# Turned q from SBUF to SBUF in four transfers a head, in a multi-query attention and feed-forward kernel on eight cores

## The edit

A turned head goes from q_turns straight to qT32, both in SBUF, in four transfers that each take 32 partitions to 128; q_kept in DRAM is gone. Partition 4a+j of the result holds what was dimension 32j+a, so the keys (k32), and q where TensorE transposes it, are written in the same order. Both heads' scaling moves from steps 2 and 3 to steps 1 and 2. The turns move from steps 3 and 4, ahead of p_lo, to steps 2 and 3, behind it. The copy to qT_hi moves ahead of the exponentials of step 4 for the first head, and from step 5 to step 6 for the second; the second head's qT_lo moves from step 6 to step 7. ScalarE's casts of feed-forward weights move from step 1 to step 3.

```diff
--- before.py
+++ after.py
@@ -56,7 +56,7 @@
 
 
     AT_Q, AT_DEN_ODD, AT_Y_ODD, AT_DEN_EVEN, AT_Y_EVEN = 0, 1, 2, 3, 6
-    AT_SCALE, AT_TURN, AT_MOVED, AT_QT = (2, 3), (3, 4), (4, 5), (5, 6)
+    AT_SCALE, AT_TURN, AT_MOVED, AT_QT = (1, 2), (2, 3), (4, 6), (5, 7)
 
     x_v = x.rearrange("(g p t) d -> g p t d", p=P, t=PT)
     wq_v = w_q.rearrange("(c p) (k n) -> k p c n", p=P, k=PAIRS)
@@ -115,7 +115,6 @@
 
         q_turns = sb("q_turns", [P, 2, OWN], F32)
         qT32 = sb("qT32", [P, 2, OWN], F32)
-        q_kept = [nc.dram_tensor(f"q_kept{hd}", [P, OWN], F32).ap() for hd in range(2)]
 
         wi8 = [sb(f"wi8_{s}", [P, C, INTER], I8) for s in ("gate", "up")]
         wd8 = sb("wd8", [P, KO, D], I8)
@@ -163,8 +162,7 @@
         qt_mm, qt_hi, qt_lo = map(sem, ("qt_mm", "qt_hi", "qt_lo"))
         q_scaled, q_turned = map(sem, ("q_scaled", "q_turned"))
         qt_moved = [sem(f"qt_moved{hd}") for hd in range(2)]
-        qt_kept = [sem(f"qt_kept{hd}") for hd in range(2)]
-        MOVED = 16
+        MOVED = 16 * QUADS
         s_mm, p_done, p_lo_done, pv_mm = map(sem, ("s_mm", "p_done", "p_lo_done", "pv_mm"))
         half_done, half_folded = map(sem, ("half_done", "half_folded"))
         a_done, p_summed = map(sem, ("a_done", "p_summed"))
@@ -314,10 +312,8 @@
                 if k >= 2:
                     sp.wait_ge(qt_lo, 2 * (k - 1) + hd + 1)
                 for i in range(QUADS):
-                    sp.dma_start(q_kept[hd].rearrange("(j a) (i n) -> i a j n", a=B, i=QUADS)[i],
-                                 q_turns[i * B:(i + 1) * B, hd, :].rearrange("a (j n) -> a j n", j=QUADS)).then_inc(qt_kept[hd], 16)
-                sp.wait_ge(qt_kept[hd], 16 * QUADS * k)
-                sp.dma_start(qT32[:, hd, :], q_kept[hd]).then_inc(qt_moved[hd], 16)
+                    sp.dma_start(qT32[:, hd, i * P:(i + 1) * P],
+                                 q_turns[i * B:(i + 1) * B, hd, :].rearrange("a (j n) -> a j n", j=QUADS)).then_inc(qt_moved[hd], 16)
 
             wq_load(2)
             wo_load(2)
@@ -440,10 +436,15 @@
                     act.wait_ge(q_turned, 2 * (k - 1))
                 for hd in range(1 if k else 2):
                     act.activation(q_units(q_sq, k, hd), q_units(ps, k, hd), ACT.Square).then_inc(q_squared, 1)
-                act.activation(q32[:, :], ps[:, :], ACT.Copy).then_inc(q_copied, 1)
+                if by_pe(k):
+                    act.activation(q32[:, :].rearrange("p (u a j) -> p u j a", a=B, j=QUADS),
+                                   ps[:, :].rearrange("p (u j a) -> p u j a", a=B, j=QUADS), ACT.Copy).then_inc(q_copied, 1)
+                else:
+                    act.activation(q32[:, :], ps[:, :], ACT.Copy).then_inc(q_copied, 1)
 
             def q_scale(k, hd):
                 act.wait_ge(q_rnorm, q_step(k))
+                act.wait_ge(q_copied, k + 1)
                 for t in range(HT):
                     u = 2 * t + hd
                     ins = act.activation(q32[:, u * DH:(u + 1) * DH], q32[:, u * DH:(u + 1) * DH], ACT.Copy, scale=rnorm[:, u:u + 1])
@@ -509,16 +510,18 @@
                         out_split(2 * k)
                     if s == AT_Q:
                         q_evac(k + 1, ps_aux)
+                    if s == AT_MOVED[0]:
+                        qt_moved_evac(k + 1, 0)
                     exps(n)
                     if s in AT_SCALE:
                         q_scale(k + 1, AT_SCALE.index(s))
-                    if s in AT_MOVED:
-                        qt_moved_evac(k + 1, AT_MOVED.index(s))
+                    if s == AT_MOVED[1]:
+                        qt_moved_evac(k + 1, 1)
                     if s == 5:
                         wo_split(k + 1)
                     if k == 1 and s == 1:
                         act.wait_ge(f_loaded, 16 * F_DMAS)
-                    if k >= 1 and s in (1, 7) and 2 * (k - 1) + s // 6 < F_CASTS:
+                    if k >= 1 and s in (3, 7) and 2 * (k - 1) + s // 6 < F_CASTS:
                         cast(2 * (k - 1) + s // 6)
             k, n = PAIRS - 2, LAST - UH
             out_split(2 * k - 1)
@@ -601,9 +604,9 @@
 
                 dve.wait_ge(k_rnorm, i + 1)
                 dve.wait_ge(v_hi, i + 1)
-                kv = ps[:, :].rearrange("p (t n) -> p t n", n=2 * DH)
-                nc.vector.tensor_tensor(k32[:, half(i), :], kv[:, :, 0:DH],
-                                        k_rnorms[:, half(i)].unsqueeze(2).broadcast_to((P, HT, DH)), ALU.mult).then_inc(k_normed, 1)
+                k = ps[:, :].rearrange("p (t s j a) -> p t s j a", s=2, j=QUADS, a=B)[:, :, 0]
+                nc.vector.tensor_tensor(k32[:, half(i), :].rearrange("p t (a j) -> p t j a", j=QUADS), k,
+                                        k_rnorms[:, half(i)].unsqueeze(2).unsqueeze(3).broadcast_to((P, HT, QUADS, B)), ALU.mult).then_inc(k_normed, 1)
 
             def v_split(i, ps):
                 dve.wait_ge(v_hi, i + 1)
@@ -753,8 +756,6 @@
                         y_add(2 * k - 1)
                     if s == UH:
                         out_split(2 * k)
-                    if s in AT_TURN:
-                        q_turn(k + 1, AT_TURN.index(s))
                     if s in AT_QT:
                         qt_moved_split(k + 1, AT_QT.index(s))
                     if s == AT_DEN_EVEN:
@@ -762,6 +763,8 @@
                     if s == AT_Y_EVEN:
                         y_add(2 * k)
                     p_split(n)
+                    if s in AT_TURN:
+                        q_turn(k + 1, AT_TURN.index(s))
                     if s == 0:
                         sum_unit(2 * k, 2)
                     if s == 1:
```

## The program it belongs to

```python
# x (4, 1024, 256); 16 query heads of 128, one shared head of keys and values
xn = _layernorm(x, g_norm)
q = xn @ Wq
k, v = split(xn @ Wkv)
q = q.reshape(B, N, HEADS, DIM_HEAD).transpose(0, 2, 1, 3) * SCALE
q, k = _l2norm(q) * sqrt(SCALE), _l2norm(k) * sqrt(SCALE)
attn = softmax(einsum('bhid,bjd->bhij', q, k))
out = einsum('bhij,bjd->bhid', attn, v)
x = _layernorm(x + _layernorm(out @ Wout, g_out))
# feed-forward, int8 weights: gate, up, silu, down
x = _layernorm(x + ffn(x))
```

## The kernel as it stood

| | before |
|---|---|
| time, median of 3 (lowest to highest) | 308.51 us (307.77 to 308.64) |
| the profiled execution, its own time | 308.71 us |
| its span on the slowest core | 306.9 us |
| TensorE busy | 282.6 us (92%) |
| VectorE busy | 268.2 us (87%) |
| ScalarE busy | 202.6 us (66%) |
| p_lo on VectorE, mean of 60 | 1,214 ns |
| p and p_hi on ScalarE, mean of 60 each | 1,026 ns |
| sum_a on VectorE, mean of 26 | 1,217 ns |
| q_kept<-q_turns, issue to landing, median of 48 | 1.8 us |
| qT<-q_kept, issue to landing, median of 12 | 2.6 us |

### Profiler output for the unedited kernel

One profiled execution on the slowest core, in us unless ns is written; L12 is line 12 of the kernel. 1 busy time (PEld: TensorE's weight loads), 2 busy tenths in 40 slices (PEclk: granted clock), 3 DMA queues, 4 the chain that ended last, 5 costly groups with the idle time before them and its releaser, 6 DMA issues.

```text
span 306.9 us, 4565 instructions; the slowest of 8 cores (300.4 to 306.9 us)
## 1 busy us (share of the span) xinstructions
PE 282.6 (92%) x1649; PEld 243.2 (79%) x1649; DVE 268.2 (87%) x431; ACT 202.6 (66%) x298; POOL 33.4 (11%) x57
## 2 busy tenths in 40 slices
PE   6988997999899989998999789998999999999991
PEld 4877875888688868876887578876899998989891
DVE  4886997979898989898989887898989998989795
ACT  2467894688688868886696567776767664434560
POOL 2361200020002000200020000100010000401122
PEclk9999998999999999999999979999999999999997
DMA  5760213100402040204020401022000000000011
GB/s 141 201 130 11 68 37 103 46 22 14 117 7 70 11 107 22 68 9 112 18 69 0 104 35 35 2 61 76 0 4 0 2 0 3 0 2 0 2 35 34
DMA packets 18663, 13.68 MB, mean 45 GB/s; under 512 B 4816, under 2 KB 16592, under 8 KB 18640
## 3 DMA queue, kind: packets, MB, share of 16 engines
q1 hardware_dynamic: 18368, 13.38, 16.5%
q10 hardware_dynamic: 272, 0.00, 0.0%
HBM read 9.71 MB, written 3.67 MB: 44 GB/s over the span
## 4 chain that ended last, share of the span: by engine, by line
DVE 35%; PE 31%; issue 10%; ACT 10%; DMA 8%; POOL 2%; SPq 2%; POOLq 0%; DVEq 0%; ACTq 0%
DVE p_lo L653 8%; PE ps_s L1055 7%; PE ps_out L1079 6%; DVE sum_a L664 5%; PE ps_aux L1029 5%; DMA qT<-q_kept 4%; DVE acc_y L696 4%; PE ps_aux L1098 4%; PE ps_s L1172 3%; ACT p L472 3%; ACT p_hi L473 3%; DMA q_kept<-q_turns 3%; DVE den L683 2%; SPq L317 2%; DVE q_turns L631 2%
## 5 line engine op out<-in xcount | busy, mean ns | idle before, releaser
L653 DVE TENSOR_TENSOR p_lo<-p,p_hi 128x1024 fp32r<-128x1024 f32 x60 | 72.7, 1214 | 17.7 <-ACT p_hi L473 17.5
L472 ACT ACTIVATE p<-ps_s 128x1024 f32<-128x1024 f32 x60 | 61.6, 1026 | 25.2 <-PE ps_s L1055 25.1
L1055 PE MATMUL ps_s<-qT_lo,kT_hi 128*128 128x512 f32 (+1 forms) x152 | 56.1, 369 | 10.5 <-DVE qT_lo L635 10.5
L473 ACT ACTIVATE p_hi<-ps_s 128x1024 fp32r<-128x1024 f32 x60 | 61.6, 1026 | 0.0
L1055 PE MATMUL ps_s<-qT_hi,kT_hi 128*128 128x512 f32 (+1 forms) x152 | 55.4, 364 | 0.0
L1055 PE MATMUL ps_s<-qT_hi,kT_lo 128*128 128x512 f32 (+1 forms) x152 | 55.2, 363 | 0.0
L1079 PE MATMUL ps_out<-p_hi,v_lo 128*128 128x512 f32 (+1 forms) x136 | 51.4, 378 | 0.0
L1079 PE MATMUL ps_out<-p_lo,v_hi 128*128 128x512 f32 (+1 forms) x136 | 50.1, 369 | 0.0
L1079 PE MATMUL ps_out<-p_hi,v_hi 128*128 128x512 f32 (+1 forms) x136 | 49.9, 367 | 0.0
L1055 PEld LDWEIGHTS ps_s<-qT_lo,kT_hi 128*128 128x128 f32 x152 | 29.1, 191 | 17.8 <-DVE qT_lo L635 13.1
L1055 PEld LDWEIGHTS ps_s<-qT_hi,kT_hi 128*128 128x128 f32 x152 | 29.1, 191 | 4.6
(11 more groups left out here) (167 smaller groups left out, 578.2 us busy)
## 6 DMA issues: line engine op xcount, KB each, us to landing
q_kept<-q_turns SPq DMA_DIRECT2D x48, 64.0 KB, 1.8
qT<-q_kept SPq DMA_DIRECT2D x12, 256.0 KB, 2.6
wq_raw<-in_L_attn_Wq_dram SPq DMA_DIRECT2D x8, 256.0 KB, 3.6
wo_raw<-in_L_attn_Wout_dram SPq DMA_DIRECT2D x8, 256.0 KB, 2.9
x_own<-in_L_attn_x_dram SPq DMA_DIRECT2D x2, 256.0 KB, 4.3
x_other<-in_L_attn_x_dram SPq DMA_DIRECT2D x2, 256.0 KB, 3.3
out_dram<-y SPq DMA_DIRECT2D x4, 128.0 KB, 1.7
wkv_raw<-in_L_attn_Wkv_dram SPq DMA_DIRECT2D x1, 256.0 KB, 5.3
```

The costliest lines, as they stand in the source:

```text
L472: act.activation(p32[n % NB][:, :], ps_s[n % 2][:, :], ACT.Exp, scale=SCALE)
L473: act.activation(p_hi[n % NB][:, :], ps_s[n % 2][:, :], ACT.Exp, scale=SCALE).then_inc(p_done, 1)
L653: nc.vector.tensor_tensor(p_lo[n % NB][:, :], p32[n % NB][:, :], p_hi[n % NB][:, :], ALU.subtract).then_inc(p_lo_done, 1)
L1055: ins = pe.matmul(ps_s[n % 2][:, j * (W // per):(j + 1) * (W // per)], kT[a][:, (j0 + j) * P:(j0 + j + 1) * P], qT[k % 2][w][:, hd, q], st ...
```

## Forecast, written ahead of the run

It took the loop from VectorE's turn through SyncE's transfer and the split into qT_lo to TensorE's scores as the bound. About +8 us less 4 us on the kernel before gave 312.3 us, 8 times in 10 between 304 and 317.

## Measured

Run time went up by 7.2%.

The changed kernel takes 330.22 us (329.71 to 331.39, 4 runs) against 308.28 us (307.77 to 308.64, 4 runs) before: ratio 1.072, interval 1.068 to 1.075, so 21.9 us slower. The prediction had the side right, but its 312.3 us and its range up to 317 were far too low.

A forecast was written before the change was run, and what follows sets the result against it.

The forecast's parts named there:

- The change makes the kernel slower, through this copy.: First head's qT_hi copy ahead of step 4's exponentials: ScalarE idles until the head lands; slower by over 0.3% given 0.57.
- qT_lo comes 1.6 us later a pair, five or six pairs, about +8 us.: Middle head pairs: exponentials, p_lo and sum_a follow the waiting copy, so qT_lo ends about 114.9, 1.6 us later; +8 us.
- Little of the 2.76 us can be won: Transfer back from DRAM, 2.76 us, is removed, but VectorE's own queue between turn and qT_lo leaves little to win.
- the 4 us taken off for pairs whose transfer landed late: Pairs with a late second transfer regain some 1 us each, the second head's copy having a step more; 4 us off.
- The other side, 302 us,: SBUF transfers land about 1.5 us earlier than DRAM ones, TensorE's 9.2 us waits mostly go: 302 us; faster given 0.32.

## Looking back

### Why the prediction named the right cause and missed the time

**The main cause.** Moving the first head's copy to qT_hi ahead of step 4's exponentials costs 26.4 us; with that copy alone put back the changed kernel takes 303.78 us instead of 330.22. ScalarE's queue is in order: it sits idle some 2.8 us a pair (16.7 us in six) for a transfer that lands 4.0 us after the turn, and the exponentials, p_lo and sum_a queue up behind that wait ahead of qT_lo, which TensorE needs. The same move in the kernel before, with nothing else changed, cost 35.4 us. It is the place that costs, not ScalarE's idle time as such: with the new route and every step in its old place ScalarE waited 12.7 us for transfers and the kernel took 303.96 us.

**"The change makes the kernel slower, through this copy."** Right, and the path through exponentials, p_lo and sum_a was named as measured.

**"qT_lo comes 1.6 us later a pair, five or six pairs, about +8 us."** Right in mechanism, too small in size. The forecast put qT_lo 8.9 us after the turn; it came after 9.5. It had taken the new transfers at the price of those to DRAM, so that the head would be in SBUF 3.2 us after the turn, and it was there after 4.0: each took 0.59 us to issue instead of 0.43 and 2.1 us to land instead of 1.8. Against the 7.1 us that the same kernel has with the copy put back, the chain is 2.4 us longer in each of six pairs: 14.9 us, measured with the clock held up.

**The term that was missing: the clock.** The sum priced a longer wait of TensorE only by its length. After about 3.9 us with next to no matmuls the granted clock fell from 1.00 to 0.65 and 0.60, so the next eighteen matmuls took 4.6 us instead of 3.1, and 5.5 us behind two of the six waits. With eleven matmuls of no use put into each wait, the clock stayed at 1.00 and the kernel took 318.70 us: the clock's part is 11.5 of the 26.4 us. This is the step that failed most, a term put at nothing: it is 11.5 of the 17.9 us between the 312.3 forecast and the 330.2 measured, and the mis-sized chain is most of the rest. The profile of before had a warning: behind its longest wait of this kind, 2.8 us, the grant was 0.50 for the next 2.8 us, and that pair took 33.6 us instead of 30.8.

**"Little of the 2.76 us can be won", and the 4 us taken off for pairs whose transfer landed late.** The first is right: with the new route and every step in its old place the kernel takes 4.8 us less than before, but the first two pairs measured gained 0.2 us each, since VectorE's own queue takes some 7.1 us from the turn to qT_lo. The 4 us is right in size and in where it lies, in pairs where the way through DRAM was late, but not in its reason. The forecast won it by copying the second head a step later; the 4.8 us came with that copy in its old place (303.96 us), and the whole change with only the first head's copy put back takes the same 303.78 us, so this hit is in part luck. The sum was then 26.4 - 4.8 = 21.6 us, against 21.9 measured.

**The other side, 302 us,** needed transfers that land about 1.5 us sooner than those to DRAM. They landed 0.3 us later. But it is nearly the time that the route gives when nothing stands waiting for it: 303.96 us with the old steps, 303.78 us with the new ones and the copy put back. The scaling and the turns a step earlier did nothing that can be seen.

### What to carry to other kernels

A consumer of a transfer belongs in an in-order engine's queue behind the work that can be done meanwhile; put ahead of it, a saved transfer becomes a wait of every engine downstream. When a change lengthens TensorE's idle stretch in a loop that repeats, read the granted clock in windows behind the longest such wait of the old profile, and price its fall beside the wait itself. To tell the two apart, fill the wait with matmuls whose results are overwritten.

### What the runs showed of the hardware

- In the kernel before, an idle stretch of TensorE of 1.3 us (112.0 to 113.3) left the clock at 1.00 behind it, and a wait of 2.79 us brought it to 0.50; in the changed kernel 3.9 us of next to no matmuls brought it to 0.65 and 0.60. With eleven matmuls of 512 columns issued into each wait it stayed at 1.00.
- The length of the wait alone did not set the loss. In the changed kernel, behind a wait of 3.67 us all eighteen matmuls ran at the lower clock (5.5 us); behind one of 3.69 us the second to fourth still took 0.39 us each, as at the full clock, and the eighteen 4.6 us.
- A 64 KB transfer from SBUF, in pieces of 512 bytes, landed in SBUF after 2.1 us and in DRAM after 1.8 us (medians of 48), and took 0.59 us to issue against 0.43. The Trainium skill, DMA: Bandwidth & Descriptors, "Anatomy of one DMA — SWDGE (gpsimd) path", where it takes apart the fixed time of a transfer that GpSimd issues, holds the confirmation of a write to be heaviest for HBM. Here SyncE issues them, and no such difference shows in the whole time to landing; the confirmation by itself was not measured. Why the transfer into SBUF takes longer to issue and to land was not tried.
- The transfers into SBUF were steadier on the slowest core: 2.1 to 2.8 us in the changed kernel and 2.1 to 3.0 with the copy put back, against 1.7 to 3.1 and again 2.5 to 4.4 us for the way out to DRAM and back.
